# Expert blocks of a routed feed-forward in two parts: eight while the last tiles are routed, seventeen behind them

## The edit

The first 17 tiles hold 1,987 tokens. However they fall on 8 experts, at least 8 blocks of 128 rows are then full. VectorE makes a first table of 8 such blocks within attention steps 153 to 157; SyncE's queue and GpSimd load their rows and weights, and TensorE runs them from the end of the attention on, with the routing of tiles 18 and 19 put between them. For tiles 18 and 19 the small routing operations move from GpSimd to VectorE. A second table gives the other 17 blocks; their number in all stays 25. GpSimd also loads the rows of 4 late blocks. The biases `b1` are turned 10 steps before the end of the attention instead of behind it; the weight slots move to a buffer of the keys, since the old place holds values still in use.

```diff
+    EARLY_TILES = TILES - NX + 1
+    EARLY_ROWS = sum(P if r % NT < NX else SEQ for r in range(EARLY_TILES))
+    EARLY = -(-(EARLY_ROWS - E * (P - 1)) // P)
+    LATE = SORTED - EARLY
+    BEFORE, Z = TILES - 2, TILES - 1
+    TABLE_AT = (EARLY_TILES - 1) * H + H + FIND + 1
+    assert TABLE_AT + 4 < LAST - 2 and EARLY == H
...
+        yo_early = y_row[:, 3 * UN:3 * UN + EARLY, :]
+        w1 = KHL[0][:, :, :].rearrange("p h n -> p (h n)").bitcast(F32)[:, 0:HELD * WB].rearrange("p (s f) -> p s f", s=HELD)
...
+        turned = Q[:, 0:P], SL[:, 3, 0:P]
...
+        POOL_EARLY = [2, 3, 4]
+        POOL_LATE = [EARLY + n for n in (1, 3, 5, 7)]
...
-        def await_rows(eng):
-
-            eng.wait_ge(bases_ready, 1)
+        def await_rows(eng, tiles):
+
+            eng.wait_ge(first_bases if tiles < TILES else bases_ready, 1)
             for t in range(NT):
-                eng.wait_ge(rows_out[t], 16 * (1 + len(range(t, TILES, NT))))
+                eng.wait_ge(rows_out[t], 16 * (1 + len(range(t, tiles, NT))))
...
-            await_rows(sp)
+            sp.wait_ge(scored, (B - 1) * STEPS)
+            sp.wait_ge(pv_done, (B - 1) * STEPS)
+            await_rows(sp, EARLY_TILES)
             load_rows(sp, 0)
+            sp.wait_ge(first_experts, 1)
+            sp.wait_ge(b1_ready, 1)
+            load_weights(0)
+            load_rows(sp, 1)
+            load_weights(1)
+            load_weights(2)
+            for i in range(5, EARLY):
+                load_rows(sp, i)
+            for i in range(3, EARLY):
+                load_weights(i)
+            await_rows(sp, TILES)
+            load_rows(sp, EARLY)
             sp.wait_ge(experts_ready, 1)
-            sp.wait_ge(b1_ready, 1)
-            sp.wait_ge(pv_done, LAST)
-            for i in range(HELD):
-                load_weights(i)
-            for i in range(HELD, SORTED):
-                if i + 2 < SORTED:
-                    load_rows(sp, i + 2)
+            load_weights(EARLY)
+            load_rows(sp, EARLY + 2)
+            for i in range(EARLY + 1, SORTED):
+                if i + 3 < SORTED and i + 3 not in POOL_LATE:
+                    load_rows(sp, i + 3)
                 load_weights(i)
...
-            for i in range(LAST, END):
-                route_out(i)
-                route(i)
-
-            act.wait_ge(lg_summed, TILES)
-            nc.scalar.activation(lg_exp[:, :], neg_lg[:, :], ACT.Gelu).then_inc(gelu_loaded, 1)
...
-            await_rows(act)
-            for i in ACT_LOADS:
-                load_rows(act, i)
+            keep_turned(BEFORE)
             evacuate_turned(0)
+            keep_logits(BEFORE)
             evacuate_turned(1)
+            sum_logits(BEFORE)
+            nc.scalar.activation(unused[:, :], ident[:, 0:E], ACT.Gelu).then_inc(gelu_loaded, 1)
+            keep_ranks(BEFORE)
             gelu(0)
             evacuate_turned(2)
-            for i in range(SORTED):
-                if i + 1 < SORTED:
-                    gelu(i + 1)
-                if i + 3 < SORTED:
-                    evacuate_turned(i + 3)
+            gelu(1)
+            keep_turned(Z)
+            evacuate_turned(3)
+            keep_logits(Z)
+            evacuate_turned(4)
+            gelu(2)
+            keep_ranks(Z)
+            sum_logits(Z)
+            for i in range(3, SORTED):
+                gelu(i)
+                if i + 2 < SORTED:
+                    evacuate_turned(i + 2)
...
+                if r == BEFORE:
+                    await_rows(pool, EARLY_TILES)
+                    pool.wait_ge(pv_done, (B - 1) * STEPS)
+                    for i in POOL_EARLY:
+                        load_rows(pool, i)
+                power(1, r)
+                third_normalisation(r)
+                stage_rows(r)
                 if r >= 1:
+                    if r - 1 == EARLY_TILES:
+                        pool.wait_ge(first_counted, 1)
                     places_by_expert(r - 1)
-                    scatter_rows(r - 1)
-            await_rows(pool)
-            for i in POOL_LOADS:
-                load_rows(pool, i)
-            for i in range(SORTED):
+                if 1 <= r <= EARLY_TILES:
+                    find_slots(r - 1)
+                    send_rows(r - 1)
+            add_beta(Z)
+            power(0, Z)
+            find_slots(BEFORE - 1)
+            for i in range(EARLY):
+                pool.wait_ge(rows_in[i], 16)
+            send_rows(BEFORE - 1)
+            power(1, Z)
+            third_normalisation(Z)
+            stage_rows(Z)
+            send_rows(BEFORE)
+            send_rows(Z)
+
+            def send_early(i):
                 pool.wait_ge(yo_ready, i + 1)
                 nc.gpsimd.indirect_dma_start(
-                    out=out_rows, in_=yo[:, i % UN, :], in_offset=None, bounds_check=TOKENS - 1, oob_is_err=False,
+                    out=out_rows, in_=yo_early[:, i, :], in_offset=None, bounds_check=TOKENS - 1, oob_is_err=False,
                     out_offset=bass.IndirectOffsetOnAxis(ap=sorted_in[:, i, TOKEN:TOKEN + 1].bitcast(U32), axis=0))\
-                    .then_inc(out_done[i % UN], 16)
+                    .then_inc(out_early, 16)
+
+            send_early(0)
+            send_early(1)
+            send_early(2)
+            await_rows(pool, TILES)
+            for i in POOL_LATE:
+                load_rows(pool, i)
+            for i in range(3, EARLY):
+                send_early(i)
+            for i in range(EARLY, SORTED):
+                pool.wait_ge(yo_ready, i + 1)
+                nc.gpsimd.indirect_dma_start(
+                    out=out_rows, in_=yo[:, (i - EARLY) % UN, :], in_offset=None, bounds_check=TOKENS - 1, oob_is_err=False,
+                    out_offset=bass.IndirectOffsetOnAxis(ap=sorted_in[:, i, TOKEN:TOKEN + 1].bitcast(U32), axis=0))\
+                    .then_inc(out_done[(i - EARLY) % UN], 16)
...
+            def normalise_rows(i):
+                dve.wait_ge(rows_in[i], 16)
+                if i >= UN:
+                    dve.wait_ge(f_turned, i - UN + 1)
+                nc.vector.tensor_scalar(xf[:, i % UN, :], sorted_in[:, i, 0:D], sorted_in[:, i, MEAN:MEAN + 1],
+                                        sorted_in[:, i, RSTD:RSTD + 1], ALU.subtract, ALU.mult).then_inc(xf_ready, 1)
+
+            def down(i):
+                dve.wait_ge(down_done, i + 1)
+                n = i - EARLY
+                to = yo_early[:, i, :] if n < 0 else yo[:, n % UN, :]
+                if n >= UN:
+                    dve.wait_ge(out_done[n % UN], 16 * (n // UN))
+                nc.vector.tensor_tensor(to, downs[i % 2], w1[:, i % HELD, FF + NF:WB], ALU.add)\
+                    .then_inc(yb_done, 1)
+                dve.wait_ge(yb_done, i + 1)
+                nc.vector.scalar_tensor_tensor(out=to, in0=to,
+                                               scalar=sorted_in[:, i, PBEST:PBEST + 1], in1=sorted_in[:, i, 0:D],
+                                               op0=ALU.mult, op1=ALU.add).then_inc(yo_ready, 1)
+
+            def late_mark(r):
+                dve.wait_ge(lg_negated, r + 1)
+                nc.vector.tensor_scalar(largest[:, :], neg_lg[:, :], neg_max[:, 0:1], 1.0, ALU.is_equal, ALU.mult)\
+                    .then_inc(largest_done, 1)
+
+            def late_choose(r):
+                dve.wait_ge(best_done, r + 1)
+                dve.wait_ge(ranks_done, r)
+                nc.vector.tensor_scalar(hot[:, :], order[:, :], best[:, 0:1], valid[:, r:r + 1], ALU.is_equal, ALU.mult)\
+                    .then_inc(hot_ready, 1)
+
+            def late_chance(r):
+                dve.wait_ge(lg_summed, r + 1)
+                dve.wait_ge(staged, r + 1)
+                nc.vector.reciprocal(row_stage[:, r % NT, PBEST:PBEST + 1], lg_den[:, :]).then_inc(pbest_done, 1)
+
+            def late_places(r):
+                dve.wait_ge(ranks_evac, r + 1)
+                dve.wait_ge(counted, r)
+                nc.vector.tensor_tensor(place[:, :], ranks[:, 0:E], running[:, :], ALU.add).then_inc(placed, 1)
+                dve.wait_ge(placed, r + 1)
+                nc.vector.tensor_tensor(running[:, :], ranks[:, E:2 * E], running[:, :], ALU.add).then_inc(counted, 1)
+
+            def late_slots(r):
+                t = r % NT
+                dve.wait_ge(slot_found, r + 1)
+                dve.wait_ge(slot_ready, r)
+                dve.wait_ge(rows_out[t], 16 * (r // NT + 1))
+                nc.vector.tensor_tensor(slot_or_skip[:, :], slotf[:, :], skip[:, r:r + 1], ALU.add).then_inc(skip_added, 1)
+                dve.wait_ge(skip_added, r + 1)
+                nc.vector.tensor_copy(slotu[:, t:t + 1], slot_or_skip[:, :]).then_inc(slot_ready, 1)
+
+            def keep_biases():
+                dve.wait_ge(b1_turned, 1)
+                nc.vector.tensor_copy(W1S.rearrange("p (e f) -> p e f", e=E)[:, :, FF:FF + NF],
+                                      Q[:, 0:E * NF].rearrange("p (e n) -> p e n", e=E)).then_inc(b1_ready, 1)
+
```

(191 more changed lines are left out.)

2 lines of the change are left out of this document (removed).

## The program it belongs to

```python
h = concat([tokens(x), txt], axis=1)               # (4, 577, 128)
h = h + attention(layernorm(h))                    # 8 heads, its own layernorm at the end
xt = layernorm(h).reshape(-1, 128)
probs = softmax(xt @ Ws + bs)                      # (2308, 8)
routes, prob_max = argmax(probs), max(probs)
y = gelu(xt @ W1[routes] + b1[routes]) @ W2[routes] + b2[routes]   # 128 -> 512 -> 128
out = h + y * prob_max
```

## The kernel as it stood

| | us |
|---|---|
| median of 3 runs | 577.11 (575.69 to 577.37) |
| the profiled execution's own time | 577.28 |
| span of its profile | 575.7 |

### One profiled run, no edit

How to read it: one execution, slowest core, us unless ns; L and a number is a source line. 1 busy time by engine, 2 the same in 40 slices (tenths; PEclk the granted TensorE clock), 3 DMA queues, 4 the chain that set the end, 5 groups by cost and what they waited for, 6 DMA issues and landing times. The chain is left out here.

```text
span 575.7 us, 13075 instructions
## 1 busy us (share of the span) xinstructions
PE 525.7 (91%) x4057; PEld 486.4 (84%) x4057; DVE 418.0 (73%) x1249; ACT 361.5 (63%) x862; POOL 184.4 (32%) x406
## 2 busy tenths in 40 slices
PE   5889999999999999999999999999999997169883
PEld 5757999888899999999999999899999996159873
DVE  3677757878889889789879788778888884414331
ACT  2386546676677767767767677767667764236551
POOL 3133201132342341332331332323341344525443
PEclk9999999999999999999999999999999999569998
DMA  8479996950101101101101101101101100065550
GB/s 249 109 156 207 198 253 135 269 140 1 43 6 38 42 4 38 43 5 40 43 1 43 39 3 41 25 20 42 44 4 38 42 8 6 7 210 193 183 188 5
DMA packets 41758, 45.51 MB, mean 79 GB/s; under 512 B 3381, under 2 KB 32607, under 8 KB 41564
## 3 DMA queue, kind: packets, MB, share of 16 engines
q1 hardware_dynamic: 39304, 41.33, 27.9%
q0 software_dynamic: 1792, 3.15, 1.8%
q10 hardware_dynamic: 596, 0.20, 0.2%
HBM read 12.93 MB, written 13.60 MB: 46 GB/s over the span
## 5 line engine op out<-in xcount | busy, mean ns | idle before, releaser
L1231 PE MATMUL O<-V,pT 128*128 128x128 f32 (+1 forms) x1600 | 205.5, 275 | 0.9 <-DVE y_row L921 0.8
L1231 PEld LDWEIGHTS O<-V,pT 128*128 128x128 f32 (+1 forms) x1600 | 191.1, 192 | 2.2 <-issue 1.9
L473 ACT ACTIVATE pT<-PT 128x640 f32<-128x640 f32 x160 | 112.0, 700 | 31.6 <-PE PT L1215 30.9
L465 ACT ACTIVATE prob<-stage,rmax 128x577 f32<-128x577 f32 x160 | 123.3, 771 | 2.5 <-DVE rmax L903 1.4
L903 DVE CUSTOM_DVE_ANT_0 stage<-SL,stage 128x577 f32<-128x577 f32 x160 | 120.6, 754 | 1.1
L896 DVE TENSOR_SCALAR stage<-SL 128x577 f32<-128x577 f32 x160 | 119.7, 748 | 1.2 <-PE SL L1201 1.0
L1201 PE MATMUL SL<-KHL,QS 128*128 128x290 f32 x320 | 118.5, 384 | 0.7 <-DVE KHL L888 0.7
L1215 PE MATMUL PT<-ident,prob 128*128 128x128 f32 (+1 forms) x800 | 115.3, 275 | 1.1 <-ACT V L457 0.6
L921 DVE SCALAR_TENSOR_TENSOR y_row<-O,rden,y_row 128x128 f32<-128x128 f32 x160 | 56.0, 350 | 70.4 <-PE O L1231 63.8
L1215 PEld LDWEIGHTS PT<-ident,prob 128*128 128x128 f32 (+1 forms) x800 | 93.5, 142 | 3.0 <-issue 3.0
L1201 PE MATMUL SL<-KHL,QX 128*128 128x290 f32 x320 | 90.3, 296 | 0.0
(11 more groups left out here) (187 smaller groups left out, 663.0 us busy)
## 6 DMA issues: line engine op xcount, KB each, us to landing
QX<-QS SPq DMA_DIRECT2D x40, 256.0 KB, 3.5
rows_by_expert<-blank SPq DMA_DIRECT2D x8, 1254.0 KB, 13.7
V<-stage SPq DMA_DIRECT2D x25, 322.0 KB, 2.8
stage<-in_x_dram SPq DMA_DIRECT2D x12, 196.0 KB
stage<-in_L_ffn_W_dram SPq DMA_DIRECT2D x1, 2048.0 KB, 11.7
stage<-in_L_tok_W_dram SPq DMA_DIRECT2D x1, 1176.0 KB, 5.4
V<-rows_by_expert SPq DMA_DIRECT2D x17, 66.0 KB, 2.0
h_row<-in_txt_dram SPq DMA_DIRECT2D x4, 256.0 KB, 7.8
```

What stands on the lines that cost most here:

```text
L465: nc.scalar.activation(prob[:, g % 2, :], score[:, g % 2, :], ACT.Exp, bias=rmax[:, g % 2:g % 2 + 1], scale=-1.0, accum_out=den[:, g % 4:g ...
L473: nc.scalar.activation(pT[:, g % 2, :], PTf[:, 0:NT * P], ACT.Copy).then_inc(pt_evac, 1)
L1231: last = nc.tensor.matmul(O[:, 0:D], pT[0:n, g % 2, t * P:(t + 1) * P], Vt[b % 2][0:n, t, h * D:(h + 1) * D], start=(t == 0), stop=(t == NX))
```

## Measured

Run time went down by 1.7%.

The kernel takes 567.54 us (565.56 to 569.43) against 577.24 us of the kernel before, timed beside it: a ratio of 0.9831, 95% interval 0.981 to 0.9852, so 9.7 us less. The profiled execution took 566.47 us with a span of 564.8 us; before, 577.28 and 575.7.

The account below looks back on a forecast made before the run. The prediction took the routing and, behind it, SyncE's queue feeding the expert blocks to bound the kernel. 15 us saved behind the table, less 1 to 2 us in the attention, left about 563 us, between 555 and 572.

Parts of the forecast that it names:

- The queue as the limit behind the table: After the routing, SyncE's queue feeding the expert blocks bounds the kernel, issuing one weight copy every 2.41 us, a row load before each.
- Eight of 25 copies off the queue, worth 15 us: Behind the table, 17 copies and 13 row loads take 36 us; last copy begins near 540 instead of 554.87: 15 us saved.
- The second table ready at about 503 us, as before: At the routing of the last tiles: second table ready at about 503 us again, shortening and lengthening about equal.
- Waiting behind expert products lengthens it about as much: In the last tiles' routing: waiting behind expert products costs about what moving small operations from GpSimd to VectorE saves.
- One to two us allowed for the attention: First table inside the attention, where VectorE is busy 100.59 of 120 us and TensorE all of it: costs 1 to 2 us.
- Slower by routing behind slow products: Tile 19's routing behind six half-clock products (12.4 us) and two table switches, 5 us lost in attention: about 582 us, chance 0.04.
- The chance of 0.93 for faster: For the whole kernel's time: faster 0.93, the same 0.03, slower 0.04.

## Review

### Why the prediction was right, and which term was off

The main cause of the outcome: the queue of SyncE, which issues a row load and a weight copy in 2.41 us, sets the end of this kernel, before and after, and the change left it fewer issues behind the table: 8 of 25 weight copies went ahead of the table, and 4 row loads fewer stand between the rest, since GpSimd loads the rows of 4 late blocks. The end hangs on the weight copy of the third block from the end. From its first copy behind the table to that one the queue took 49.6 us before (505.28 to 554.87) and 32.2 us after (511.08 to 543.29): 17.4 us less. The 12 issues fewer make 14.5 us of it, an estimate at 1.2 us each; the rest is shorter stops of the queue. It began 5.8 us later, because the second table came 6.2 us later than the one table of before. The remainder, 11.6 us, is what that copy moved; 11.1 us arrive at the last result, 10.9 us at the end of the span, 9.7 us in the medians. How much the 4 row loads brought by themselves, which need no early block, no run separates: 4.8 us by the same estimate.

- **The queue as the limit behind the table: right.** With 8 of the 16 row loads between its copies moved to another engine's queue, and nothing else changed, the kernel before took 572.12 us instead of 576.93, and its products ran at TensorE's own 1.89 us per block. With 5 more row loads moved in the changed kernel it took 562.17 us instead of 567.54. A copy takes longer to land (median 2.7 us) than the queue needs to issue the next (1.2 us), so copies overlap and the issue sets the pace. The Trainium skill, on the page "SBUF — State Buffer" (section "The DMA setup-cost knee"), gives a transfer about 2 us that do not scale with the bytes and 436 GB/s for the rest, which would be, as an estimate by that page, 2.8 us for one copy of 322 KB. The trace agrees, with a median of 2.7 us from issue to landing in the changed kernel.
- **Eight of 25 copies off the queue, worth 15 us: the pace right, the saving too small by a misread line.** The forecast added up 36 us for 17 copies and 13 row loads, at half of 2.41 us each. From the first row load behind the second table to the last copy they took 35.8 us (509.96 to 545.74). But the copy at 554.87 us, from which the 15 us were counted, is that of the third block from the end; the last one before the change begins at 557.42. Last copy against last copy the same sum gives about 17 us, and 17.4 were measured.
- **The second table ready at about 503 us, as before: wrong, and the largest term by which 563 us missed 567.54.** The bases were ready at 509.01. Of the 6.2 us, 2.4 us had been lost before the last attention values began (486.41 instead of 484.04), and 3.8 us lay between those values and the bases (22.6 us instead of 18.8), where the forecast had nothing. "Waiting behind expert products lengthens it about as much" as VectorE shortens it was the step that failed. With the routing run through ahead of all blocks that stretch took 17.1 us, so the products in between cost 5.5 us. VectorE's small operations alone, put into the kernel before, shortened its 18.8 us by 1.5, with no effect on the time that stands out of the noise (576.88 us against 576.93). With tile 19's routing moved forward by one or two places in the engines' fixed orders, the bases came at 505.17 us and the kernel took 563.5 us. The number 563 was in part luck: the saving was 2.4 us too small in the sum, and this term 3.8 us too hopeful.
- **One to two us allowed for the attention: too little.** From the step whose values VectorE adds near 452 us to the last such addition the changed kernel took 36.00 us (452.45 to 488.45), the one before 33.28 (452.15 to 485.43), so 2.7 us. Of these 1.3 us fall in the last two steps: in the one VectorE waits for early rows that have not landed before it adds a head's values, in the other for GpSimd's part of an earlier tile's routing (1.84 us idle). The Trainium skill, on the page "PSUM — Partial Sum Buffer" (section "Engine vs sequencer instructions"), calls the queues of ScalarE, VectorE and GpSimd strictly first in, first out; the trace agrees, with 1.55 us idle for a DMA while the head's values had to wait behind it. The other 1.4 us arise in the steps that hold the bias copy and the first table; that these are the cause was not tried, and no run separates the two.
- **Slower by routing behind slow products: it happened in part.** The down product of block 0 took 2.07 us at the lower clock, and two loads of ScalarE's table of 1.28 us each stand within the routing of tile 19. All of this together, less what VectorE saved, made the 3.8 us above, not the 20 us that would have turned the sign.
- **Not foreseen: the slots.** With the routing first, the table came at 502.41 us, 6.6 us sooner, and the kernel was slower than the changed one, 570.89 us: the queue stood before the eighth early copy, which needs a slot that only block 0's result frees (507.39), and its first copy for the late blocks began at 511.62. So the products in the hole do matter, by what they free; of the 9.7 us that run, with 7 copies early but no product in the hole, had 6.0.
- **The chance of 0.93 for faster: too high, if faster is to mean 2 per cent.** The kernel is 1.7 per cent faster (1.5 to 1.9), clear of the noise but short of that margin.

### What to carry to other kernels

When a table or a routing step holds back a pipeline, find what sets the pace behind it: work moved ahead gains what it takes of that resource's time (here a queue's issue slots, 17.4 us), less every microsecond by which the table itself comes later. In the engines' fixed orders move the long chain forward, but leave as much early work ahead of it as frees the buffers that the next stage waits for: here two blocks ahead of the table took 563.5 us, three 567.54 and none 570.89. Where one DMA queue is the chain and another engine has room, moving issues is the cheaper change: it brought 4.8 us to the kernel before without any early block, and 5.4 us on top of the change.

### What the hardware showed beside that

The granted clock of TensorE fell from 1.00 to 0.71 in the stretch from 490 to 500 us, although the engine was busy for 8.07 of the 10 us before and 7.18 us of that stretch: filling a hole for the most part did not keep it at 2.4 GHz. The eight instructions of a down product, 1.06 us in the timeline at the full clock, took 2.07 us there.

The weight copy of the third block from the end took 4.24 us to land in the changed kernel and 3.52 us before, which gave 0.7 us of the gain back. It began 1.2 us behind the copy ahead of it (542.08 to 543.29), before 2.4 us; whether that is the reason was not tried.
